# A graph-attention kernel: the adjacency mask from Sign, the attention factors of four heads in one VectorE pass, and a test for negative entries in layer 1

### What is the reference?

```python
# layer 0, four heads of 64
Wh = (h @ W).reshape(n, H, D)
e = leaky_relu(e_i[:, None, :] + e_j[None, :, :], 0.2)
e = where(adj == 0, -inf, e + adj[:, :, None])
out = elu(einsum('ijh,jhd->ihd', softmax(e, axis=1), Wh))
x = layernorm(x + out)
# layer 1
scores = x @ H_v
logits = where(adj != 0, adj * scores[None, :], min)
x = layernorm(x + softmax(logits, axis=1) @ x)
```

### Which lines change?

The mask factor is made by Sign instead of Abs with a huge scale, and GpSimd's clamp of it goes. Head 3 gets the same factors as the others; its outer product is made by GpSimd, and one VectorE pass takes the maximum and the product for all four heads. The spare row tile `a_next`, its copy on VectorE, and the limit test on head 3's factor go; the row of head 3 is loaded when GpSimd is done with the strip, that of head 2 one outer product earlier. In layer 1 ScalarE makes an extra Relu of -adj for each pair, whose row sums are kept, and the verdict at the end sends the inputs to the general path if one of them is above zero.

```diff
@@ factors, ScalarE
-            act.activation(F.z[:, :, 0:HD], F.t[:, :, 0:HD], ACT.Exp, scale=SLOPE)
-            act.activation(F.z[:, :, HD:H], F.t[:, :, HD:H], ACT.Exp, scale=1.0).then_inc(exp_made, 1)
-            act.activation(F.t[:, :, 0:HD], F.t[:, :, 0:HD], ACT.Exp, scale=1.0 - SLOPE)
-            act.activation(F.t[:, :, HD:H], F.t[:, :, HD:H], ACT.Exp, scale=SLOPE - 1.0).then_inc(exp_made, 1)
+            act.activation(F.z[:, :, :], F.t[:, :, :], ACT.Exp, scale=SLOPE).then_inc(exp_made, 1)
+            act.activation(F.t[:, :, :], F.t[:, :, :], ACT.Exp, scale=1.0 - SLOPE).then_inc(exp_made, 1)
@@ layer 0, the loads of the row factors
-                    if h == HD:
-                        gate(sp, a_taken, s, sp_passed)
+                    if h == H - 1:
+                        gate(sp, at_pool, s * T, sp_passed)
                     elif h >= HA:
-                        gate(sp, at_pool, s * T, sp_passed)
+                        gate(sp, ab_freed, s, sp_passed)
@@ layer 0, VectorE
-                if c == 0:
-                    dve.drain()
-                    need(dve, ab_loaded[HD], s * 16 + 16)
-                    dve.tensor_copy(ab[:, HD, :], a_next[:, :]).then_inc(a_taken, 1)
-                    dve.drain()
-                w = W[:, c % RING, 0:HD, :]
-                dve.scalar_tensor_tensor(out=w, in0=w, scalar=1.0, in1=g.unsqueeze(1).to_broadcast([P, HD, SUP]),
-                                         op0=ALU.max, op1=ALU.mult)
-                dve.scalar_tensor_tensor(out=W[:, c % RING, HD, :], in0=ab[:, HD, :], scalar=F.t[:, c, HD:H], in1=g,
+                w = W[:, c % RING, :, :]
+                dve.scalar_tensor_tensor(out=w, in0=w, scalar=1.0, in1=g.unsqueeze(1).to_broadcast([P, H, SUP]),
                                          op0=ALU.max, op1=ALU.mult).then_inc(w_made, 1)
@@ layer 0, GpSimd
-                for h in range(HA, HD):
+                for h in range(HA, H):
+                    if c == 0:
+                        gate(pool, ab_loaded[h], s * 16 + 16, pool_passed)
                     last = pool.tensor_scalar(W[:, c % RING, h, :], ab[:, h, :], F.t[:, c, h:h + 1], 0.0, ALU.mult, ALU.add)
+                    if c == T - 1 and h < H - 1:
+                        last.then_inc(ab_freed, 1)
...
-                pool.tensor_scalar(shown[:, g % 2, :, :], shown[:, g % 2, :, :], SHOWN, 0.0, ALU.min, ALU.max)
-                pool.drain()
                 pool.tensor_tensor(out=part, in0=part, in1=shown[:, g % 2, :, :], op=ALU.mult).then_inc(g_made, 1)
@@ layer 0, ScalarE
-                act.activation(shown[:, g % 2, :, :], part, ACT.Abs, scale=HUGE)
+                act.activation(shown[:, g % 2, :, :], part, ACT.Sign)
@@ layer 1, VectorE (turn) and ScalarE (exponentiate)
+                need(dve, signs_read, s * PAIRS + (g - RING + 1))
...
+                need(act, signs_read, s * PAIRS + (g - 1))
+                act.activation(under[:, g % 2, :], at[:, g % RING, :], ACT.Relu, scale=-1.0,
+                               accum_out=below[:, bass.ds(s * PAIRS + g, 1)]).then_inc(signs_read, 1)
```

More of the change, by code:

```diff
@@ L22 @@
 HIDDEN = -3.0e38
-HUGE = 1.0e37
-SHOWN = 0.0625
 HA = 2
-HD = 3
-U_LIMIT = 1.0e10
 SEEN = -1.0e38
@@ L654, in fast_layer0 @@
         shown = sb("shown", [P, 2, WB, 64])
-        ab, a_next = sb("ab", [P, H, SUP]), sb("a_next", [P, SUP])
+        ab = sb("ab", [P, H, SUP])
         W = sb("W", [P, RING, H, SUP])
@@ L672, in fast_layer0 @@
         ab_loaded = [sem(f"ab_loaded{h}") for h in range(H)]
-        ab_used, a_taken, sums_copied, pool_passed = sem("ab_used"), sem("a_taken"), sem("sums_copied"), sem("pool_passed")
+        ab_used, ab_freed, sums_copied, pool_passed = sem("ab_used"), sem("ab_freed"), sem("sums_copied"), sem("pool_passed")
         back_made, agg_made, low_made, ex_made = sem("back_made"), sem("agg_made"), sem("low_made"), sem("ex_made")
@@ L714, in load_ab @@
                         gate(sp, ab_used, (s - 1) * (HA - 1) + h + 1, sp_passed)
-                    sp.dma_start(a_next[:, :] if h == HD else ab[:, h, :], sh.a_dram[h:h + 1, bass.ds(s * SUP, SUP)].to_broadcast([P, SUP])
+                    sp.dma_start(ab[:, h, :], sh.a_dram[h:h + 1, bass.ds(s * SUP, SUP)].to_broadcast([P, SUP])
                                  ).then_inc(ab_loaded[h], 16)
@@ L845, in outer @@
             def outer(s, c):
-                if c == 0:
-                    for h in range(HA, HD):
-                        need(pool, ab_loaded[h], s * 16 + 16)
                 gate(pool, mm_done, s * T + (c - RING + 1), pool_passed)
-                for h in range(HA, HD):
+                for h in range(HA, H):
+                    if c == 0:
+                        gate(pool, ab_loaded[h], s * 16 + 16, pool_passed)
                     last = pool.tensor_scalar(W[:, c % RING, h, :], ab[:, h, :], F.t[:, c, h:h + 1], 0.0, ALU.mult, ALU.add)
+                    if c == T - 1 and h < H - 1:
+                        last.then_inc(ab_freed, 1)
                 last.then_inc(at_pool, 1)
@@ L1108, in _ @@
             dve.tensor_reduce(ok[:, 0:1], fine[:, 0, :, :].rearrange("p h t -> p (h t)"), AX.X, ALU.min)
[L1109 to L1114, removed]
             dve.wait_ge(tops_reduced, 1)
@@ L1122, in _, with fast_layer1 @@
             dve.tensor_tensor(out=sh.neg_bound[:, :], in0=tops[:, 2, 1:2], in1=tops[:, 1, 0:1], op=ALU.mult)
-def fast_layer1(nc, sh, R, R1, adj, out):
+def fast_layer1(nc, sh, R, R1, below, adj, out):
     with ExitStack() as ctx:
@@ L1139, in fast_layer1 @@
         y, out1 = sb("y", [P, 2, D]), sb("out", [P, 2, D])
+        under = sb("under", [P, 2, 2 * SUP])
         st, mv, r, eps = sb("st", [P, 6]), sb("mv", [P, 2, 4]), sb("r", [P, 1]), sb("eps", [P, 1])
@@ L1143, in fast_layer1 @@
         eps_made, ones_made, sp_passed = sem("eps_made"), sem("ones_made"), sem("sp_passed")
-        turned, exp_made, w_made, mm_done = sem("turned"), sem("exp_made"), sem("w_made"), sem("mm_done")
+        turned, exp_made, signs_read, w_made, mm_done = sem("turned"), sem("exp_made"), sem("signs_read"), sem("w_made"), sem("mm_done")
         xn_loaded, acc_read = sem("xn_loaded"), sem("acc_read")
@@ L1314, in _, with verdict @@
             halves(pe, body)
-def verdict(nc, ok, R1, bad):
+def verdict(nc, ok, R1, below, bad):
     with ExitStack() as ctx:
@@ L1325, in verdict @@
         both = ctx.enter_context(nc.sbuf_tensor("v_both", [P, 2], F32))
+        least = ctx.enter_context(nc.sbuf_tensor("v_least", [P, 2], F32))
         per_part, reduced = sem("v_part"), sem("v_reduced")
@@ L1332, in _ @@
             dve.tensor_scalar(large[:, :], R1[:, :], TINY1, None, ALU.is_ge)
+            dve.reduce_max(least[:, 0:1], below[:, :], AX.X)
             dve.drain()
+            dve.tensor_scalar(least[:, 1:2], least[:, 0:1], 0.0, None, ALU.is_equal)
             dve.tensor_tensor(out=fine[:, :], in0=fine[:, :], in1=large[:, :], op=ALU.mult)
@@ L1338, in _ @@
             dve.tensor_tensor(out=both[:, 0:1], in0=both[:, 0:1], in1=ok[:, 0:1], op=ALU.mult)
+            dve.drain()
+            dve.tensor_tensor(out=both[:, 0:1], in0=both[:, 0:1], in1=least[:, 1:2], op=ALU.mult)
             dve.drain()
@@ L1354, in program @@
         R1 = ctx.enter_context(nc.sbuf_tensor("R1", [P, T], F32))
+        below = ctx.enter_context(nc.sbuf_tensor("below", [P, NS * PAIRS], F32))
         bad = ctx.enter_context(nc.sbuf_tensor("bad", [P, 1], I32))
@@ L1365, in program @@
                 score_columns(nc, sh, F, ok)
-            fast_layer1(nc, sh, R, R1, adj, out)
-        verdict(nc, ok, R1, bad)
+            fast_layer1(nc, sh, R, R1, below, adj, out)
+        verdict(nc, ok, R1, below, bad)
         failed = nc.alloc_registers("guard_failed", engines=mybir.ALL_ENGINES)
```

### What does the profiler show before the change?

The page is one execution under the profiler, slowest core; times in us unless marked ns, Lnnn a source line. Parts: engine busy times, 40 slices in busy tenths (PEclk is TensorE's granted clock), DMA queues, the critical chain, the costliest instruction groups (busy, mean ns, idle before and its releaser), DMA issues. The chain is left out here.

```text
span 5339.1 us, 80859 instructions
## 1 busy us (share of the span) xinstructions
PE 4910.6 (92%) x25172; PEld 2314.2 (43%) x25172; DVE 4482.7 (84%) x4367; ACT 3403.9 (64%) x5248; POOL 2887.8 (54%) x3024
## 2 busy tenths in 40 slices
PE   6799999999989989999999999589999999999998
PEld 4122222222212212222222222178888888888887
DVE  5899999999999999999999999657767676676775
ACT  2677778778777777787777787534444444444443
POOL 0878889888888888888888888500000000000000
PEclk9899999999999999999999999799999999999999
DMA  8645454554454454544545444299888887888883
GB/s 208 119 93 98 93 95 92 99 97 85 96 103 90 93 93 92 101 91 90 97 90 101 93 86 92 56 198 175 160 150 166 152 161 147 153 159 153 166 158 68
DMA packets 616547, 628.55 MB, mean 118 GB/s; under 512 B 27648, under 2 KB 603776, under 8 KB 616064
## 3 DMA queue, kind: packets, MB, share of 16 engines
q1 hardware_dynamic: 616064, 622.60, 61.5%
HBM read 605.55 MB, written 16.92 MB: 117 GB/s over the span
## 5 line engine op out<-in xcount | busy, mean ns | idle before, releaser
L1020 PE MATMUL l_acc<-l_W,V 128*64 128x512 f32 x8192 | 2011.3, 612 | 245.4 <-DVE l_W L782 162.3
L1310 PE MATMUL l_acc<-l_x,l_w 128*128 128x257 f32 x8192 | 1794.1, 382 | 73.1 <-DMA l_x<-x_dram 35.7
L780 DVE SCALAR_TENSOR_TENSOR l_W<-l_W,l_gT 128x1536 f32<-128x1536 f32 x1024 | 1781.3, 1740 | 48.4 <-issue 30.0
L932 ACT ACTIVATE l_W<-l_ab,fac_t 128x512 f32<-128x512 f32 x2048 | 1355.8, 711 | 649.4 <-PE l_den L1022 591.9
L1310 PEld LDWEIGHTS l_acc<-l_x,l_w 128*128 128x128 f32 x8192 | 1565.1, 191 | 302.2 <-issue 67.4
L1276 ACT ACTIVATE l_w<-l_at,neg_bound,sq 128x512 f32<-128x512 f32 x1024 | 777.7, 806 | 1035.1 <-PE l_acc L1310 1021.8
L859 POOL TENSOR_TENSOR adj_ring<-adj_ring,l_shown 128x1024 f32<-128x1024 f32 x512 | 1221.8, 2386 | 79.5 <-issue 8.4
L1020 PEld LDWEIGHTS l_acc<-l_W,V 128*64 128x64 f32 x8192 | 501.5, 137 | 1684.4 <-issue 867.8
L1022 PE MATMUL l_den<-l_W,fac_z 128*32 128x512 f32 x8192 | 1107.2, 606 | 8.7 <-issue 8.6
L1214 DVE SCALAR_TENSOR_TENSOR l_w<-l_at,l_w 128x1024 f32<-128x1024 f32 x512 | 624.4, 1220 | 523.9 <-ACT l_w L1276 523.8
L1254 POOL TENSOR_TENSOR l_mv<-l_mv,l_eps 128x1 f32<-128x1 f32 x64 | 12.1, 190 | 1704.7 <-DVE l_mv L1231 1704.7
(11 more groups left out here) (117 smaller groups left out, 1099.3 us busy)
## 6 DMA issues: line engine op xcount, KB each, us to landing
adj_ring<-in_adj_dram SPq DMA_DIRECT2D x1024, 512.0 KB, 9.0
f_first<-in_adj_dram SPq DMA_DIRECT2D x32, 512.0 KB, 6.8
l_ab<-a_dram SPq DMA_DIRECT2D x48, 256.0 KB, 4.0
f_x_in<-in_x_dram SPq DMA_DIRECT2D x64, 128.0 KB, 4.1
E<-in_x_dram SPq DMA_DIRECT2D x64, 128.0 KB, 9.9
x_dram<-l_y SPq DMA_DIRECT2D x64, 128.0 KB, 1.7
l_x<-x_dram SPq DMA_DIRECT2D x16, 512.0 KB, 16.0
l_xn<-x_dram SPq DMA_DIRECT2D x16, 512.0 KB, 11.4
```

The costliest lines, as they stand in the source:

```text
L780: dve.scalar_tensor_tensor(out=w, in0=w, scalar=1.0, in1=g.unsqueeze(1).to_broadcast([P, HD, SUP]), op0=ALU.max, op1=ALU.mult)
L932: last = act.activation(W[:, c % RING, h, :], ab[:, h, :], ACT.Copy, scale=F.t[:, c, h:h + 1])
L1020: pe.matmul(acc[h // 2][half, :], V[:, c, h, :], W[:, c % RING, h, :], start=(c == 0), stop=(c == T - 1))
L1310: mm = pe.matmul(acc[b][it][:, 0:D + 1], w[:, g % RING, h * SUP + it * P:h * SUP + (it + 1) * P], X1[:, c, :], start=(c == 0), stop=(c == ...
```

### How fast was the old version?

| | before |
|---|---|
| time, median of 3 | 5337.56 us |
| the profiled execution: time, span | 5340.84 us, 5339.1 us |
| TensorE busy | 4910.6 us (92%) |
| VectorE busy | 4482.7 us (84%) |
| ScalarE busy | 3403.9 us (64%) |
| GpSimd busy | 2887.8 us (54%) |
| granted TensorE clock, mean | 0.971 |

### What was predicted before the run?

VectorE was taken to set layer 0's pace; savings of 138 and 38 us made 176, GpSimd and coupling gave part back, leaving 144 off. Layer 1 added nothing: 5190 us, 5130 to 5290 in 8 of 10 cases.

### Faster or slower?

The kernel now needs 1.5% less time.

The changed kernel takes 5259.66 us (median of four runs, 5252.51 to 5265.04), the kernel before 5338.35 us beside it. The ratio is 0.9849, with a 95% interval of 0.9831 to 0.9866: 79 us or 1.5% less. The profiled execution of the changed kernel took 5255.44 us, its span is 5253.4 us.

The account below looks back on a forecast made before the run.

Parts of the forecast that it names:

- 144 us: Layer 0: the total forecast saving, with a strip at 195 us after VectorE and GpSimd lose a little to each other.
- layer 1 was to give nothing: Layer 1: the added Relu fits into ScalarE's waits on TensorE, 2.0 us a pair, so no time is added.
- from 204 to 193 us: Layer 0: VectorE's time for a strip of 32 pairs falls this far through savings together worth 176 us.
- 2 us for GpSimd: Layer 0: GpSimd at 191 us a strip, coupled to VectorE at 193 through a ring of four, makes 195.
- the forecast of 195: Layer 0: microseconds a strip takes after the change, with VectorE and GpSimd close and coupled through a ring of four.
- The term of 38 us for the copy of the next strip's row: Layer 0, VectorE: the copy, 6.6 us and 5.4 of waiting in five strips, goes, saving 38 us over 16.
- The strip time of 204 us: Layer 0 before the change: 32 pairs of 6.37 us each, with VectorE taken to set the pace.
- The merged pass: Layer 0, VectorE: 512 more elements cost about 0.505 us against head 3's 0.64, saving 0.135 us a block, 138 over 1024.
- GpSimd's work for a pair of blocks: Layer 0: mask product and four outer products, 2.386 + 4 x 0.695 = 5.17 us a pair, 165 us a strip.
- the feared way to a slower kernel: ScalarE: Sign not sharing Exp's activation table, two 1.28 us loads a pair, about 6150 us; slower given 0.11.

### Why was the prediction right on the direction and wrong on the size?

The prediction was 5190 us with a range of 5130 to 5290; the kernel takes 5259.66. The range holds it, the gain is 79 us where 148 were forecast, and it does not come from where it was forecast. Layer 0 was to give 144 us and gave 37; layer 1 was to give nothing and gave 40. That the range holds the time is luck: without the 40 us of layer 1, which have nothing to do with the forecast, it would be about 5300 us and outside. And at 1.5% the gain is under the 2% from which a kernel is called faster here; the prediction gave 0.84 to faster and 0.05 to the same time.

**The main cause.** In layer 0 TensorE's own pace stood directly under VectorE's, and the loop's jumps took back half of what was left. One block of four numerator and four denominator products started no sooner than 2.86 us after the one before it in any run. With VectorE's pass cut to half and GpSimd's mask work halved as well, the blocks of the changed kernel still started 2.86 us apart, and layer 0 fell by no more than a further 63 us. In the kernel before, a pair of blocks takes VectorE 5.97 us and TensorE 5.73, so a faster VectorE could give at most a quarter of a microsecond a pair, some 120 us over 512 pairs if all of them waited for VectorE, besides what TensorE waits for at other places. With layer 0's loop written out in both kernels, so that no engine jumps back there, the change is worth 81.8 us in layer 0 (3115.9 against 3197.7 us); with the loops it is worth 37.4. So of the forecast 144 us, 62 are missing without jumps too, 44 went at the jumps, and 37 were left.

**The step that failed: TensorE was left out of the sum.** The prediction let VectorE set the pace of layer 0, took a strip (64 blocks) from 204 to 193 us on it, and added 2 us for GpSimd. TensorE, busy for 93% of layer 0, has no term in it, and no reason is given. A queue of matmuls looks busy and has a pace; the pace is read from the starts. They are 2.86 us apart in the kernel before as well, in six blocks of ten (of all 1023 distances between starts, 61% are under 2.9 us before and 81% after). Sixty-four blocks make 183 us, the transposes of the strip before 2 us, TensorE's gap at the boundary 7.0 us with the jumps and 4.2 without: 189 to 192 us, close under the forecast of 195. Where three engines are that close, what VectorE saves in a block in which TensorE sets the pace is lost. Without jumps the strip fell from 200.5 to 195.3 us, by 5 us and not by 9; that the last figure meets the forecast of 195 is chance, as the forecast came down from 204. The term of 38 us for the copy of the next strip's row gave next to nothing: the copy stood at the boundary, where TensorE waits anyway, and without jumps the gap there fell from 4.2 to 3.9 us, 4 us over fifteen boundaries.

**The strip time of 204 us held something else.** It was used as VectorE's own time, with the difference to the passes carried along unchanged. The strips between jumps average 203.9 us before and 202.1 us after; written out, 200.5 and 195.3. So some 3 us of the old strip and 7 us of the new one are the jump back of the loop. TensorE's gap at a boundary grew from 7.0 to 10.1 us, because it waits for ScalarE's copy of the sums and ScalarE's first instructions after its jump come 3.8 to 6.7 us late, where it was 2.6 to 4.2; VectorE's, which came 3.2 to 4.2 us after its jump, now come 4.6 to 6.1 us after it. GpSimd's went the other way, from 3.3 to 3.6 down to 2.4 to 2.7. After the gap TensorE also runs at half clock: 156 us of layer 0 are at 1.2 GHz, against 124 before and 65 when the changed kernel is written out. Of 82 us the jumps took 44 back. ScalarE alone is not the key: with its loop running two strips an iteration, so that it jumped at every second boundary only, the changed kernel took 5255.92 us, against 5259.66.

**The sizes of the passes were right.** The merged pass was put at 2.25 us and takes 2.27; the Relu at 1.3 us and takes 1.23; GpSimd's work for a pair of blocks at 5.17 us, and its rows after give 2.389 + 4 x 0.699 = 5.19. The Sign pass takes 1044 ns as the Abs did (1043), with no table loads beside it, so the feared way to a slower kernel did not occur. GpSimd, which was thought to be as slow as VectorE and to cost a few microseconds a strip, does delay VectorE: 73.7 us in the whole, about 5 us a strip. But all of it lies in the first six blocks of a strip, where TensorE has just stood still and hardly waits for VectorE.

**Layer 1: nothing was added, and 40 us fell out.** That the Relu fits into ScalarE's waits was right: without it layer 1 takes 1791.2 us, with it 1791.5. But the kernel before lost 40 us there that its profile showed and the prediction passed over: five waits of TensorE of 5.5 to 6.1 us, put down to "issue", each followed by half clock. The instructions behind TensorE's jump were fetched behind a burst of `adj` loads. In the new program another engine, ScalarE, is late after its own jump (6.4 to 7.1 us where it was 0.2), so the burst comes 3.5 us later and the fetch goes ahead of it. That the burst is the cause was shown with the kernel before, all else unchanged, when its loads of layer 1 came one pair later: 5302.24 against 5344.87 us, layer 1 1790.0 us. The gain of layer 1 is an accident of the program, not an effect of what the change is for.

The Trainium skill, page "Runtime: NRT & Kernel Launch", section "Instruction fetch mechanics", says that a taken branch to a target outside the loaded window has to wait for a DMA fetch of the target. The trace agrees: 4.6 to 6.1 us pass after VectorE's jump in layer 0 of the changed kernel, and where all jumps there are written out it falls by 89 us.

What stays open: why an engine has its instructions at hand after a jump in one program (ScalarE in layer 1, 0.2 us before) and not in another (6.4 us and more after), and why ScalarE and VectorE come later after their jumps in layer 0 than they did, was only seen, not tried. Nor were VectorE and GpSimd lightened one at a time. Nor was it tried why the preparation, whose code is nearly the same in all, ends 8.6 us sooner in the changed kernel's profile; among eight profiles its end lies between 158.1 and 167.5 us.

### What carries over to other kernels?

Before you price a cut on the busiest engine, read the pace of the next one from the distance of its starts in a stretch where it does not wait; a pipelined matmul stream that is 93% busy may have nothing left to give. Split the time of an iteration into its body and its boundary, and look for "issue" waits and half clock behind a loop's jump: they are time that no pass accounts for, and any edit of the program can make them come or go. To see what a change is worth by itself, compare both kernels with the jumps taken out.

### What did the runs show of the hardware?

- A jump back costs an engine nothing visible or some microseconds, and which of the two depends on the program. From the branch to the first instruction behind it, in layer 0, before and after the change: VectorE 3.2 to 4.2 and 4.6 to 6.1 us, GpSimd 3.3 to 3.6 and 2.4 to 2.7 us, ScalarE 2.6 to 4.2 and 3.8 to 6.7 us. In layer 1: ScalarE 0.2 and 6.4 to 7.1 us, VectorE 0.3 us in both, but 6.6 to 6.8 us when the Relu pass was left out of the changed kernel. Records right behind a branch mislead: an instruction handed out ahead of the jump can start after it (in the kernel before, VectorE's last pass of a strip started 0.4 us after the branch).
- In layer 1 a jump cost TensorE at most 0.25 us when the packet of its instructions began 3 us ahead of the last product's end, and 5.5 to 6.1 us when a burst of loads, issued 6.2 us ahead of that end, went first.
- After a standstill of 5.8 us TensorE ran at half clock (0.50) for about 6 us; each such stall cost some 8 us in all (39.7 us over five).
- With layer 0 written out the changed kernel's four runs lie within 4.4 us, against 12.5 us for its four runs with the loops.
